# A fused attention and soft-MoE kernel: phi's load and one load of expert weights placed elsewhere in the DMA queue

### Which function is being tuned?

```python
def xattn(hc, hq, w_sim, b_sim, W_qv, b_qv):        # hc: layernorm(x), (4, 1024, 256); hq: context, (4, 77, 256)
    Sim = (hc @ w1)[:, :, None] + (hq @ w2)[:, None, :] + einsum('bid,bjd->bij', hc * w3, hq) + b_sim[0]
    hq_hat = einsum('bij,bjd->bid', softmax(Sim, axis=2), hq)
    hc_bar = einsum('bi,bid->bd', softmax(max(Sim, axis=2), axis=1), hc)[:, None, :]
    return concatenate([hc, hq_hat, hc * hq_hat, hc * hc_bar], -1) @ W_qv + b_qv

def ffn(x, phi, W, b):                              # phi: (256, 64, 32); W: (64, 256, 256)
    logits = einsum('bmd,dnp->bmnp', x, phi)
    dispatch = softmax(logits, axis=0)              # over the 4 batches
    combine = softmax(logits over all 64 * 32 slots)
    slots = einsum('bmd,bmnp->bnpd', x, dispatch)
    y = einsum('bnpd,nde->bnpe', slots, W) + b
    return einsum('bnpd,bmnp->bmd', y, combine)

x = x + xattn(layernorm(x), ctx, ...)
x = x + ffn(layernorm(x), phi, W, b)
```

### Which lines change?

SyncE's list is written out call by call. Two entries stand elsewhere: `load_phi` comes behind `turn_attn(0)`, and `load_experts(1)` behind the transposes of own tiles 0 and 1. `load_experts(0)`, `load_experts(1)` and the own transposes each carry the waits that stood once ahead of them. VectorE has one more wait, on a semaphore that it raises itself earlier in its list.

```diff
-            for g in range(G):
-                b, t0 = divmod(g * GT, MT)
...
-            sp.dma_start(phi32, phi_rows).then_inc(phi_in, 16)
...
+            def load_phi():
+                sp.dma_start(phi32, phi_rows).then_inc(phi_in, 16)
...
-            load_experts(0)
-            load_experts(1)
-            for t in range(OWN):
-                turn_own(t)
...
             def load_experts(c):
-                if c >= 2:
-
+                if c < 2:
+                    sp.wait_ge(mix_done[0], G)
+                    sp.wait_ge(mix_done[1], G)
+                    sp.wait_ge(x1_hi, G - GB)
+                    sp.wait_ge(x1_lo, G - GB)
+                else:
                     sp.wait_ge(y_done, c - 1)
                     sp.wait_ge(y_biased, c - 1)
...
+            load_first(0); load_first(1); load_first(2); load_first(3); load_context(); load_x(1); load_wqv()
+            load_x(2); load_x(3); load_x(4); load_x(5); load_x(6); load_x(7); place_context(); turn_attn(0); load_phi()
+            turn_attn(1); place_values(); turn_attn(2); turn_attn(3); turn_attn(4); turn_attn(5); turn_xn2(0)
+            turn_xn2(1); turn_attn(6); turn_attn(7); turn_x1(2, 0); turn_x1(2, 1); turn_x1(3, 0); turn_x1(3, 1)
+            turn_x1(4, 0); turn_x1(4, 1); turn_x1(5, 0); turn_x1(5, 1); turn_x1(6, 0); turn_x1(6, 1); turn_x1(7, 0)
+            turn_x1(7, 1); load_experts(0); turn_own_high(0); turn_own_low(0); turn_own_high(1); turn_own_low(1)
+            load_experts(1); turn_own_high(2); turn_own_low(2); turn_own_high(3); turn_own_low(3); load_experts(2)
...
                     dve.wait_ge(y_done, c + 1)
                     dve.wait_ge(bias_in[c % 2], 16 * NQ * (c // 2 + 1))
                     wait(dve, y_hi, c)
+                    wait(dve, y_lo, c)
```

More of the change, by code:

```diff
@@ L370, in _, with load_x, load_first, load_context @@
         def _(sp):
-            for g in range(G):
+            def load_x(g):
                 b, t0 = divmod(g * GT, MT)
[L373 to L379, removed]
-            sp.dma_start(phi32, phi_rows).then_inc(phi_in, 16)
+                sp.dma_start(xres_b[:, b, t0:t0 + GT], x_tiles[:, b, t0:t0 + GT]).then_inc(x_in[g], 16)
+            def load_first(i):
+                sp.dma_start(xres_b[:, 0, i:i + 1], x_tiles[:, 0, i:i + 1]).then_inc(x_first[i], 16)
+            def load_context():
+                sp.dma_start(hq, ctx_rows.rearrange("b j d -> j b d")).then_inc(hq_in, 16)
+            def load_wqv():
+                sp.dma_start(wqv, w_qv.rearrange("(k p) e -> p k e", p=P)).then_inc(wqv_in, 16)
+            def load_phi():
+                sp.dma_start(phi32, phi_rows).then_inc(phi_in, 16)
             def turn_attn(g):
@@ L386, in turn_attn @@
                                        attn_rows[:, g % 2]).then_inc(at_in[g], 16)
[L388 to L409, removed]
@@ L411, in _, with place_context, place_values @@
-            for k in range(2):
-                sp.wait_ge(mix_done[k], G)
-            def turn_own(t):
+            def place_context():
+                sp.wait_ge(hq_lo, 1)
+                sp.dma_start(hqh[J:P, 0], hq_low[0:J_1]).then_inc(hq_placed, 16)
+                sp.dma_start(hqh[0:J_2, 1], hq_low[J_1:J]).then_inc(hq_placed, 16)
+                sp.dma_start(hqh[J_2:J_2 + J, 1], hqh[0:J, 0]).then_inc(hq_placed, 16)
+            def place_values():
+                sp.wait_ge(hw_lo, 2)
+                sp.dma_start(hwh[J:P, 0], hw_low[0:J_1]).then_inc(hw_placed, 16)
+                sp.dma_start(hwh[0:J_2, 1], hw_low[J_1:J]).then_inc(hw_placed, 16)
+                sp.dma_start(hwh[J_2:J_2 + J, 1], hwh[0:J, 0]).then_inc(hw_placed, 16)
@@ new lines, in turn_xn2, with turn_x1 @@
+            def turn_xn2(part):
+                sp.wait_ge((xn2_hi, xn2_lo)[part], 1)
+                sp.dma_start_transpose(ownt[:, part].rearrange("p t h m -> p (t h) m"),
+                                       xnh[:, part, 0:OWN].rearrange("p t d -> p (t d)")).then_inc(x1_in[0], 16)
+            def turn_x1(g, part):
+                sp.wait_ge((x1_hi, x1_lo)[part], g - GB + 1)
+                sp.dma_start_transpose(dxt[:, g, part].rearrange("p t h m -> p (t h) m"),
+                                       x1_cut[:, (g - GB) % STAGES, part]).then_inc(x1_in[g], 16)
@@ L414, in turn_own, with turn_own_high, turn_own_low @@
+            def turn_own_high(t):
+                sp.wait_ge(mix_done[0], G)
+                sp.wait_ge(mix_done[1], G)
                 sp.wait_ge(own_hi_ready, OWN_PIECES * (t + 1))
                 sp.dma_start_transpose(eth[:, :, HI, t], own_halves[HI][t]).then_inc(own_hi_in, 16)
+            def turn_own_low(t):
+                sp.wait_ge(mix_done[0], G)
+                sp.wait_ge(mix_done[1], G)
                 for k in range(OWN_PIECES):
@@ L427, in load_experts, with store @@
                     sp.dma_start(bias[S * q:S * q + S, c % 2], b_rows[c, q].partition_broadcast(S)).then_inc(bias_in[c % 2], 16)
-            load_experts(0)
-            load_experts(1)
-            for t in range(OWN):
-                turn_own(t)
-            for c in range(2, NC):
-                load_experts(c)
-            for t in range(OWN):
+            def store(t):
                 sp.wait_ge(result, t + 1)
                 sp.dma_start(out_tiles[:, t], xres[:, t]).then_inc(result_out, 16)
+            load_first(0); load_first(1); load_first(2); load_first(3); load_context(); load_x(1); load_wqv()
[5 more added lines that the diff above has]
+            load_experts(1); turn_own_high(2); turn_own_low(2); turn_own_high(3); turn_own_low(3); load_experts(2)
+            load_experts(3); load_experts(4); load_experts(5); load_experts(6); load_experts(7); store(0); store(1)
+            store(2); store(3)
             sp.wait_ge(result_out, 16 * OWN)
```

### What does the profiler show before the change?

How to read it: one execution, slowest core, us unless ns; L and a number is a source line. 1 busy time by engine, 2 the same in 40 slices (tenths; PEclk the granted TensorE clock), 3 DMA queues, 4 the chain that set the end, 5 groups by cost and what they waited for, 6 DMA issues and landing times.

```text
span 379.6 us, 8646 instructions; the slowest of 8 cores (374.4 to 379.6 us)
## 1 busy us (share of the span) xinstructions
PE 353.0 (93%) x3109; PEld 277.1 (73%) x3109; DVE 290.5 (77%) x522; ACT 269.4 (71%) x603; POOL 274.6 (72%) x299
## 2 busy tenths in 40 slices
PE   4888799989898899998899998999999999999996
PEld 3757588877667377675777787788788788788785
DVE  2799968897995888888799987888668668657713
ACT  2668886865356579786889777888768768768740
POOL 3255499869697748787899868897777777777750
PEclk9989999999998998899998889989889889889899
DMA  7995311211245369965704362070070080080001
GB/s 176 239 301 162 85 30 28 58 31 28 56 85 103 64 135 277 245 123 111 112 3 150 101 206 45 16 235 3 16 236 2 6 245 2 8 244 2 2 0 57
DMA packets 65845, 38.21 MB, mean 101 GB/s; under 512 B 40860, under 2 KB 65239, under 8 KB 65547
## 3 DMA queue, kind: packets, MB, share of 16 engines
q1 hardware_dynamic: 65785, 37.65, 39.9%
q10 hardware_dynamic: 18, 0.00, 0.0%
HBM read 26.53 MB, written 0.52 MB: 71 GB/s over the span
## 4 chain that ended last, share of the span: by engine, by line
PE 62%; DVE 14%; issue 7%; POOL 5%; ACT 5%; DMA 4%; SPq 1%; DVEq 0%; ACTq 0%; POOLq 0%
PE log_ps L1206 28%; PE slot_ps L1223 10%; PE out_ps L1254 6%; DMA r_x<-in_x 4%; PE misc_ps L1240 4%; DVE small L800 2%; PE slot_ps L1166 2%; PE slot_ps L1170 2%; PE out_ps L1186 2%; DVE r_at L968 2%; PE misc_ps L1166 1%; PE misc_ps L1170 1%; POOL r_diff L481 1%; PE out_ps L1103 1%; SPq L375 1%
## 5 line engine op out<-in xcount | busy, mean ns | idle before, releaser
L1206 PE MATMUL log_ps<-r_phi,r_x 128*128 128x256 f16 x1152 | 147.6, 289 | 6.1 <-DVE r_at L968 6.0
L1206 PEld LDWEIGHTS log_ps<-r_phi,r_x 128*128 128x128 f16 x1152 | 118.2, 103 | 29.7 <-issue 10.1
L519 POOL TENSOR_TENSOR r_gate<-r_at 128x512 f32<-128x512 f32 x64 | 84.3, 1321 | 25.1 <-ACT r_at L701 24.8
L952 DVE TENSOR_REDUCE r_attn<-log_ps 128x256 f32<-128x768 f32 x64 | 61.0, 954 | 30.7 <-PE log_ps L1206 29.8
L968 DVE SCALAR_TENSOR_TENSOR r_at<-r_attn,log_ps 128x768 f32<-128x768 f32 x64 | 60.6, 950 | 2.3 <-POOL r_gate L519 1.1
L533 POOL TENSOR_TENSOR r_diff<-r_cut,r_diff 128x256 f16<-128x256 f32 x64 | 46.1, 724 | 19.5 <-ACT r_diff L723 19.2
L701 ACT ACTIVATE r_at<-r_at 128x768 f32<-128x768 f32 x64 | 53.3, 832 | 5.6 <-DVE r_at L968 4.4
L1223 PE MATMUL slot_ps<-r_diff,r_own 128*128 128x256 f16 x384 | 53.8, 289 | 0.0
L527 POOL TENSOR_TENSOR r_ctx<-r_gate 128x256 f32<-128x256 f32 x64 | 48.4, 760 | 6.7 <-DVE r_ctx L960 6.2
L960 DVE SCALAR_TENSOR_TENSOR r_ctx<-r_at,r_ctx 128x256 f32<-128x256 f32 x64 | 44.6, 697 | 10.6 <-ACT r_ctx L715 10.2
L1223 PEld LDWEIGHTS slot_ps<-r_diff,r_own 128*128 128x128 f16 x384 | 39.3, 103 | 8.2 <-issue 1.3
(11 more groups left out here) (147 smaller groups left out, 611.1 us busy)
## 6 DMA issues: line engine op xcount, KB each, us to landing
r_w<-in_L_ffn_W SPq DMA_DIRECT2D x8, 2048.0 KB, 10.2
r_x<-in_x SPq DMA_DIRECT2D x7, 512.0 KB, 13.6
r_own<-in_L_ffn_phi SPq DMA_DIRECT2D x1, 2048.0 KB, 15.1
r_diff<-in_L_ffn_b SPq DMA_DIRECT2D x32, 64.0 KB, 6.9
r_w<-in_L_xattn_W_qv SPq DMA_DIRECT2D x1, 1024.0 KB, 9.8
r_x<-in_x SPq DMA_DIRECT2D x4, 128.0 KB, 3.3
out<-r_x SPq DMA_DIRECT2D x4, 128.0 KB, 1.8
r_w<-in_ctx SPq DMA_DIRECT2D x1, 308.0 KB
```

The costliest lines, as they stand in the source:

```text
L519: pool.tensor_tensor(pair_sum[:, s % 2], e[:, 0:2], e[:, 2:4], ALU.add).then_inc(pair_ready, 1)
L952: dve.tensor_reduce(top[:, s % 2], diffs_ps[s % 2].rearrange("p b n -> p n b"), AX.X, ALU.max).then_inc(diff_top, 1)
L1206: last = pe.matmul(diffs_ps[s % 2][:, b - 1], dxt[:, g, xs, t, h], phh[:, ws, h, c * CW:c * CW + CW], start=(n == 0 and h == 0), stop=(n = ...
```

### What were the times without the change?

| | before |
|---|---|
| median time | 367.33 us |
| profiled execution, span of its slowest core | 379.6 us (cores: 374.4 to 379.6 us) |
| PE busy | 353.0 us (93%) |
| DVE busy | 290.5 us (77%) |
| ACT busy | 269.4 us (71%) |
| POOL busy | 274.6 us (72%) |
| chain that ended last, by engine | PE 62%, DVE 14%, issue 7%, POOL 5%, ACT 5%, DMA 4% |

### What happened to the run time?

The kernel now needs 2.2% more time.

The changed kernel takes 1.0224 times as long as the kernel before, 95% interval 1.0177 to 1.0270. With 367.1 us before, that is 375.3 us, 8.2 us more. The forecast was 370.3 us, within 366.7 to 373.4 us. Executions in which a whole die had run at a lower clock are left out of every ratio here.

What follows compares the result with a forecast made beforehand. Bound by four engines in fixed order handing tiles to each other, so a late transfer stalls all. Of a 4.6 us stop 1.5 us is regained: 367.3 + 3.1 = 370.4 us; predicted 370.3 us, 8 in 10 within 366.7 to 373.4 us.

Steps and rivals of the forecast that it cites:

- a stop of 4.6 us: ScalarE's first gated copy: values land at about 48 us, used at 43.35 us before; ScalarE stands some 4.6 us.
- 1.5 us would be regained: After the stop, up to 130 us, where engines are not quite full: 1.5 of the 4.6 us regained.
- the move of the second load of expert weights: SyncE's queue, the change's second half: costs and brings nothing, as the products needing these transposes and weights come much later.
- The reading beside it: First own transpose: the second expert load, leaving the queue early, held it up, 5.54 us to issue instead of 1.79.
- phi, issued at 36.2 us, lands at 46.4 us: SyncE's queue behind the first attention transpose: phi leaves at 36.2 us, takes 10.2 us, lands at about 46.4 us.
- the small transfers behind it come late: Second attention transpose and three value copies stand behind phi in the same queue; copies land at about 48 us.
- The rival in which the x tiles or the first transpose gain from phi's absence: Last x tiles land a microsecond or two earlier, transposes overtake phi: 366 us; chance of faster by over 0.3%: 0.17.

Runs made afterwards that it cites:

- undisturbed order: Only the second load of expert weights moved behind half of the own transposes, phi in its old place, against the kernel before: 1.0003, 366.7 us.

### Why was the prediction wrong: the direction held, the stop was longer and nothing of it came back?

The forecast was 370.3 us, 8 times in 10 at most 373.4 us, from a stop of 4.6 us of which 1.5 us would be regained. The changed kernel took 375.3 us, 8.2 us more than before.

The main cause of the measured 8.2 us: phi's 2 MB are now loaded in front of the second attention transpose and of the three copies that place the values, all engines run out of work until these have landed, and the whole delay is kept to the end. With phi's move alone the kernel took 1.0241 times as long as before. With only half of phi moved the delay of the first gated copy fell from 6.1 to 3.2 us and the ratio to 1.0143.

- That the move of the second load of expert weights costs and brings nothing was right: with that move alone the ratio was 1.0003, interval 0.9981 to 1.0025. The reading beside it was not: the second load was said to hold up the first transpose of the own softmax weights (5.54 us to issue). With the second load behind it that transpose still took 5.3 to 6.9 us over the cores, so the first load is enough to slow it.
- That phi, issued at 36.2 us, lands at 46.4 us was right in its duration: 10.0 us measured on core 1, 8.8 to 10.9 us over the cores, for 10.2 us taken from a load of the same size. It was issued at 34.89 us on core 1 and was there at 44.9 us.
- That the small transfers behind it come late and hold up the first gated copy on ScalarE was right in kind. On core 1 TensorE waited as long (7.7 us), for the second attention transpose. I put the reason to the queue. With phi issued by ScalarE, in a queue of its own, the kernel was no faster (1.0247): the DMA engines were 99% busy beside phi (38 to 40 us), and SyncE's two transposes took 7.84 us to issue on core 1 instead of 2.85 us. One queue is not needed for this loss. As phi then stood beside the first attention transpose too, that run does not tell what a second queue alone would save.
- The first step that failed is the size of the stop: "some 4.6 us later", of which 1.6 us were for the small transfers after phi had landed. On core 1 they took 5.1 us, from 44.9 us to 49.99 us. The transpose behind phi alone had blocked SyncE for 5.82 us, so the last copy was issued at 43.7 us instead of 40.1 us, or 13.1 us instead of 8.3 us after the first context copy. Over the cores the gated copy came 4.8 to 8.4 us late against the undisturbed distance of 11.59 us, median 6.1 us. The time goes by the slowest core, and I had worked out one core.
- The second step that failed is the 1.5 us to be regained up to 130 us. The distance from the first context copy to the own transposes is 41.43 us in the undisturbed order, equal on all cores within 0.03 us; with the change it is 46.5 to 51.1 us, median 49.0 us. So the delay had grown there from 6.1 to 7.5 us, in the medians. From there to the end it is about 290.4 or 292.0 us on every core, with the change or with only the expert weights moved. That VectorE was busy for only 67.8 of the 80 us from 60 to 140 us gave nothing back. I read it so: as all engines stop together, in fixed lists that wait for each other, they go on afterwards in the same rhythm.
- What was left out is TensorE's clock. While TensorE stood, the granted clock fell to 0.50, that is 1.2 GHz, and on some cores it was still so while the next products ran (core 3: up to 56 us, 8 us after its gated copy). From the gated copy to the own transposes four cores lost up to 0.2 us more; on them the clock was back, and the first two mixing products took 0.38 us. The other four lost 0.5 to 2.3 us more, and there the two took 0.6 us. No run with the change keeps TensorE busy in the stop, so for the change itself the clock's share is argued from this. It is shown where phi was loaded behind the copies of the values: with TensorE kept busy in its wait, the way from phi's conversion to the own transposes fell from 32.1 to 29.9 us. This agrees with the Trainium skill, "TensorE: Matmul & The Clock Gate", section "Part 1: The HAM clock gate", which gives 1.2 GHz for an idle array.
- The rival in which the x tiles or the first transpose gain from phi's absence came to nothing: the first context copy started at 30.4 us (median of cores), against 30.2 us with phi in its old place.

The sum as it should have stood: 6.1 us of stop, no regain, 1.4 us more by the own transposes, makes 7.5 us on a median core; between the slowest cores of the changed kernel and of the one with only the expert weights moved, which both need 292.0 us from the own transposes to the end, it is 372.1 - 364.4 = 7.7 us, and the ratio gives 8.2 us.

### What carries over to other kernels?

As here, a large load can be cheap where it is, if it lands while nothing small is wanted, even when its own landing time looks long (15.1 us) and its tiles are used 10 us later. Before it is moved, list the small transfers that will be under way with it, and hold the time of its bytes and the slow passing of what stands behind it against their first use, on the slowest core. Where engines in fixed lists stop together, count the whole stop as lost, and look at what TensorE does in it.

### What was not expected of the hardware?

- A DMA transpose beside a 2 MB load takes 3.7 to 6.3 us to issue over the 8 cores instead of about 1.4 us, and landed 14.3 us after its issue on core 1, against 3.1 to 3.7 us before.
- The same holds when the load runs in ScalarE's queue: two transposes took 7.84 us on core 1 and 9.56 us on core 5 to issue. No run shows by which step beside the load they are slowed.
- With only the expert weights moved, 8 cores kept the same distance of 41.43 us between two transfers to 0.03 us. In the kernel before seven did, and one was 1.0 us longer after a stretch at a granted clock of 0.50. So a delay of a few tenths can be read from the median of the cores, where the comparisons of times had intervals of 0.2 to 0.5% to each side.
- With phi loaded behind the copies of the values TensorE stood for 7.45 us on core 1 and went on at 0.50. 112 small products in that gap kept the granted clock at 1.00 and shortened the way from phi's conversion to the transposes of the own rows by 2.3 us (median of the cores); a gain in the time of the whole kernel was not shown by it (1.0220 against 1.0262, intervals that overlap).
- In the same two kernels one subtraction on VectorE (128x512, f16 from f32) took 2.19 to 2.21 us on all 8 cores instead of 0.77 us, beside a subtraction of GpSimd, and held up TensorE by 1.4 us. The reason stays open.
